# A transformer block on eight cores: PSUM banks moved from the ring of maxima to the ring of scores

## What was changed

The ring of scores gets the bank `DB` as a fourth. The ring of maxima products and change-of-halves work keeps three. The third query tile ("tile C") of the next queries is issued, copied and split one pair later, at position 22. The first product behind the attention loop that uses `DB` waits for the last exponential in place of the last piece of turn work in that bank.

```diff
-RING = 3
-TURN_BANKS = (SM, SM + 1, SM + 2, DB)
+SCORE_BANKS = (ST, ST + 1, ST + 2, DB)
+RING = len(SCORE_BANKS)
+TURN_BANKS = (SM, SM + 1, SM + 2)
...
 PE_AT = {"turn 2": -5, "turn 3": -1, "by feature 1": 5, "turn 4": 5, "by feature 2": 7, "project 0": 13,
-         "project 1": 13, "features 01": 19, "features 2": 20, "tile A": 21, "tile B": 21, "tile C": 21}
+         "project 1": 13, "features 01": 19, "features 2": 20, "tile A": 21, "tile B": 21, "tile C": 22}
 ACT_AT = {"round 0": 3, "round 1": 5, "round 2": 6, "features 0": 19, "features 1": 19, "features 2": 19,
-          "tile A": 21, "tile B": 21, "tile C": 21}
+          "tile A": 21, "tile B": 21, "tile C": 22}
 DVE_AT = {...
-          "lo 2": 21, "tile A": 21, "tile B": 21, "tile C": 21}
+          "lo 2": 21, "tile A": 21, "tile B": 21, "tile C": 22}
...
     def turn_wait(*turn):
 
         n = turn_of[turn] - len(TURN_BANKS)
-        if n >= 0:
-            return turn_done(n)
-        return (v_evac, 1) if turn_bank(*turn) == DB else None
-
-    def last_turn_in_db():
-
-        return turn_done(max(n for n in range(len(turns)) if TURN_BANKS[n % len(TURN_BANKS)] == DB))
+        return turn_done(n) if n >= 0 else None
 
     def scores_bank(i, pair):
-        return ST + (2 * i + pair) % RING
+        return SCORE_BANKS[(2 * i + pair) % RING]
...
-        free = last_turn_in_db()
+        free = (exp_done, 2 * SLOTS)
```

## What the kernel has to compute

```python
h1 = _ln(x, n1_g, n1_b)
x = _attn(h1, h1, q1, k1, v1, o1_w, o1_b, heads) + x
h2 = _ln(x, n2_g, n2_b)
x = _attn(h2, context, q2, k2, v2, o2_w, o2_b, heads) + x
h3 = _ln(x, n3_g, n3_b)
proj = h3 @ ff_w1 + ff_b1
a, g = jnp.split(proj, 2, axis=-1)
ff = a * jax.nn.gelu(g, approximate=False) @ ff_w2 + ff_b2
return ff + x
```

## Where the time went without the edit

| | before |
|---|---|
| time, median of 3 (all) | 285.59 us (292.13, 274.5, 285.59) |
| profiled execution, its own time | 273.49 us |
| its span, slowest core (all cores) | 271.8 us (266.5 to 271.8) |
| TensorE busy | 237.4 us, 87% |
| VectorE busy | 173.7 us, 64% |
| ScalarE busy | 161.5 us, 59% |
| GpSimd busy | 88.7 us, 33% |

### One profiled run, no edit

How to read it: one execution, slowest core, us unless ns; L and a number is a source line. 1 busy time by engine, 2 the same in 40 slices (tenths; PEclk the granted TensorE clock), 3 DMA queues, 4 the chain that set the end, 5 groups by cost and what they waited for, 6 DMA issues and landing times.

```text
span 271.8 us, 6571 instructions; the slowest of 8 cores (266.5 to 271.8 us)
## 1 busy us (share of the span) xinstructions
PE 237.4 (87%) x1895; PEld 172.8 (64%) x1895; DVE 173.7 (64%) x329; ACT 161.5 (59%) x310; POOL 88.7 (33%) x103
## 2 busy tenths in 40 slices
PE   0097998899999988989989899997899799999995
PEld 0085775555556574545655554654566799999994
DVE  6775377887889964798895396899700457432212
ACT  8375314888887568657786746779835355403321
POOL 7555700113040227011046902028010329533222
PEclk9999999999999999999999998999659799999999
DMA  6998924000110305300004108234140000010001
GB/s 153 266 347 278 368 101 106 11 23 25 22 48 3 118 5 165 119 20 3 2 23 155 34 2 266 79 111 145 30 132 2 0 2 0 2 48 2 2 1 48
DMA packets 12697, 22.21 MB, mean 82 GB/s; under 512 B 3656, under 2 KB 7192, under 8 KB 12664
## 3 DMA queue, kind: packets, MB, share of 16 engines
q1 hardware_dynamic: 11848, 19.57, 23.6%
q0 software_dynamic: 816, 2.23, 2.5%
HBM read 12.08 MB, written 1.74 MB: 51 GB/s over the span
## 4 chain that ended last, share of the span: by engine, by line
PE 72%; ACT 8%; issue 8%; DVE 5%; DMA 5%; ACTq 0%; SPq 0%; POOL 0%; DVEq 0%; POOLq 0%
PE ps L322 25%; PE ps L598 13%; PE ps L566 11%; PE ps L579 8%; PE ps L753 6%; ACT pr L829 4%; DMA wk2r<-wk 3%; DVE nm L1010 3%; PE ps L611 2%; PE ps L522 1%; PE ps L515 1%; DMA qs<-rows 1%; ACT onraw L847 1%; ACT rows L836 1%; PE ps L627 1%
## 5 line engine op out<-in xcount | busy, mean ns | idle before, releaser
L1010 DVE TENSOR_REDUCE nm<-ps 128x1 f32<-128x512 f32 x160 | 101.3, 682 | 25.9 <-PE ps L566 25.2
L829 ACT ACTIVATE pr<-ps 128x512 f32<-128x512 f32 x160 | 86.3, 601 | 24.3 <-PE ps L579 22.5
L579 PE MATMUL ps<-qs,ks 64*128 64x256 f32 x320 | 64.7, 317 | 6.7 <-ACT pr L829 5.5
L566 PE MATMUL ps<-ks,qs 63*128 63x512 f32 x160 | 61.3, 450 | 0.3
L579 PEld LDWEIGHTS ps<-qs,ks 64*128 64x128 f32 x320 | 44.7, 192 | 17.0 <-issue 16.2
L598 PE MATMUL ps<-pr,v 128*17 128x256 f32 x640 | 44.8, 401 | 0.0
L566 PEld LDWEIGHTS ps<-ks,qs 63*128 63x128 f32 x160 | 27.1, 185 | 21.0 <-issue 20.1
L322 PE MATMUL ps<-h,wah 128*128 128x256 f32 x200 | 39.1, 291 | 0.0
L322 PEld LDWEIGHTS ps<-h,wah 128*128 128x128 f32 x200 | 32.0, 198 | 0.8 <-issue 0.7
L927 ACT ACTIVATE gate<-ps,small_sb 128x256 f32<-128x256 f32 x20 | 9.4, 474 | 30.0 <-PE ps L322 30.0
L322 PE MATMUL ps<-h,wal 128*128 128x256 f32 x120 | 26.1, 286 | 0.0
(11 more groups left out here) (126 smaller groups left out, 347.6 us busy)
## 6 DMA issues: line engine op xcount, KB each, us to landing
war<-wa SPq DMA_DIRECT2D x6, 640.0 KB, 5.1
wbr<-wb SPq DMA_DIRECT2D x2, 800.0 KB, 6.6
outs<-onraw SPq DMA_DIRECT2D x8, 128.0 KB, 2.1
qs<-sq POOLq DMA_DIRECT2D x8, 128.0 KB, 2.3
wqk1r<-wqk SPq DMA_DIRECT2D x3, 320.0 KB, 10.1
qs<-sq SPq DMA_DIRECT2D x7, 128.0 KB, 2.4
ks<-sq_v SPq DMA_DIRECT2D x3, 256.0 KB, 5.0
ks<-sq_pr SPq DMA_DIRECT2D x3, 256.0 KB, 3.2
```

What stands on the lines that cost most here:

```text
L566: nc.tensor.matmul(ps[:, turn_bank("smax", i, qt), :], qs[rows_of(h, STACK), h // 2, toks], keys_of(p)[0][rows_of(h, STACK), h // 2, :], s ...
L579: ins = nc.tensor.matmul(ps[:, scores_bank(i, pair), (kt % 2) * HALF:(kt % 2) * HALF + HALF], keys_of(p)[0][rows_of(h, ROWS), h // 2, kt * ...
L829: nc.scalar.activation(pr_pairs[pair][:, i % ring, :, :].rearrange("p k n -> p (k n)"), ps[:, scores_bank(i, pair), :], ACT.Exp, scale=SCA ...
L1010: nc.vector.tensor_reduce(nm[:, G % 2, qt, row:row + 1], ps[:, turn_bank("smax", i, qt), :], AX_X, ALU.max, negate=True).then_inc(smax_use ...
```

## Measured

Change in run time: +6.0%.

| | before | changed |
|---|---|---|
| time, median (lowest to highest), 4 runs each | 281.0 us (274.5 to 292.13) | 291.77 us (291.26 to 292.52) |
| ratio to before, 95% interval | | 1.0595 [1.0516, 1.0673] |
| profiled execution, its own time | 273.49 us | 291.33 us |
| spans of the eight cores | 266.5 to 271.8 us | 286.1 to 289.6 us |
| median granted TensorE clock of the two dies | 0.973, 0.973 | 0.935, 0.934 |

The change made the kernel 6% slower. Some executions, of the kernel before above all, were disturbed on one die and are left out of the ratio, so the level to compare with 291.77 us is about 275 us and not the median of 281.0.

What follows compares the result with a forecast made beforehand. The prediction took the attention loop as the bound, with TensorE, VectorE and ScalarE in step. From 274 us, +5 for the lost turn bank and -2 for the fourth score bank gave 277 us, range 270 to 288.

Steps and rivals of the forecast that it cites:

- the likeliest case: Whole kernel: time within 2% of before, chance 0.54; faster by over 2% 0.13, slower by over 2% 0.33.
- The fourth score bank takes the wait for exponentials away: Attention loop: at most 5.5 us of TensorE's waits removed; about 2 us given back where ScalarE has extra work.
- In plain stretches one wait replaces another of equal length: Plain attention stretches: fourth maxima product waits for first reduction, scores go at about 70.1 against 70.04; counted 0.
- The 0.14 us of handing over: Plain stretch: time from the first reduction's end, about 69.83, to hand over, before the 0.12 us maxima product.
- There are about 48 pieces of VectorE work in which a reduction holds the chain: Over three halves, where VectorE also handles a query tile: perhaps 0.1 us each for one bank less, +5 us.
- The one row given for the step: Where VectorE has extra query-tile work: cited as a reduction holding the chain already with four banks.
- Issuing the third query tile one pair later: Tile at position 22 in the attention loop: claimed worth nearly nothing.
- the new condition on the last phase: Changed wait condition for the last phase: claimed worth nearly nothing.
- The range: Whole kernel: 270 to 288 us around 277, made wider upwards for the median of 285.59.

## Review

### Why the prediction was wrong

The prediction was 277 us with a range of 270 to 288 us, within 2% as the likeliest case. Measured were 291.77 us, 6% above before. The main cause is the bank taken from the ring of PSUM banks that maxima products and change-of-halves work fill in turn: with that ring at three and the scores left at three as well, the kernel was 7.3% slower. The reductions that hold those banks set how much of it shows: with every reduction shortened from 683 to 420 ns (the changed kernel against the kernel before, both so cut) only 1.9% of the 6% loss remained.

To say where the time went, the attention loop is divided by ScalarE's 20 copies of the outputs into 19 intervals. On cores at full clock they took 147.1 us in all before and about 157.8 us after the change.

- **The fourth score bank takes the wait for exponentials away, and is worth about 2 us.** Right. The idle time of the scores behind exponentials fell from 5.5 to 0.9 us. Taking that bank away again cost about 1.3% by the times, with intervals that overlap, and 2.2 us of the loop at full clock.
- **In plain stretches one wait replaces another of equal length, counted as 0.** The mechanism was right, in the order forecast: the fourth maxima product waits for the first reduction, 0.47 us idle, and the scores queue behind it. The size was a little off: the scores come 0.13 us later in such a block, and the plain intervals of a group grew by 0 to 0.5 us of about 6. The 0.14 us of handing over were as counted. But a reduction was counted as 0.62 us, a quarter of four in a row (2.48 us), and a bank is free only when the first one has ended, which took 0.70 us.
- **There are about 48 pieces of VectorE work in which a reduction holds the chain; one bank less costs perhaps 0.1 us at each, +5 us.** This is the step that failed. With three banks in either ring the loop at full clock was about 12.9 us longer than before, of which about 1 us may belong to the later query tile; so the term was nearer 12 than 5 us. The 0.1 us had no row behind it. The one row given for the step, a reduction on the chain of the kernel before at 77.19 us, was a wait for data: the transposes behind it read that reduction's result, and their bank was free already. It said nothing about the price of a bank.

  More than half of the net loss at full clock, 5.6 of 10.7 us, stands in three stretches where a half's outputs are turned back and projected: 11.5, 11.4 and 11.4 us became 13.3 us each. There a bank of three is asked for by a piece whose holder is a split or a reduction that stands late in VectorE's own list. Shorter reductions did little there: 12.4 us against 10.7 and 10.8 with the same cut before, so 1.6 us of the loss stayed in each of the two that can be compared, and with it a wait of a maxima product for the split of an output, up to 0.8 us. TensorE takes its matmuls in order, so a maxima product for a head seven slots ahead, which nobody needs yet, holds up the scores, outputs and transposes that VectorE and ScalarE are waiting for. Both engines wait longer for TensorE (42.2 against 25.9 us before reductions, 34.8 against 24.3 us before exponentials), while TensorE stands idle 12.7 us before its maxima products, against 0.3 us: the three now take turns where they overlapped. "TensorE: Matmul & The Clock Gate" in the Trainium skill, section "Step-by-step: what each phase is for", states that only weight loads are pulled ahead and that matmuls stay in program order. The trace agrees: the score product goes 0.12 us behind the maxima product that waited, with its own bank free.
- **The clock was left out altogether.** The median granted clock of the dies fell from 0.973 to 0.935 and 0.934. At the lower level the 16 matmuls of a projection took 4.13 us instead of 2.58. As a mean of the eight cores, clock as granted, the loop grew by 17.3 us, of which 10.7 us stand at full clock; the other 6.6 us are an estimate of what the lower clock added. It was a consequence and no cause of its own: with shorter reductions in the same ring of three banks the clock was 0.980 and 0.983. The Trainium skill, "TensorE: Matmul & The Clock Gate", section "A second HAM failure mode: psum-queue depth-cycling", tells of a kernel that cycles through PSUM banks, idles briefly between groups of matmuls, and so swings between the two levels of the clock. This case agrees in kind: on the slowest core the clock fell to 0.50 behind 4 us in which TensorE was busy for 3.40 us and no idle stretch was longer than 0.34 us.
- **Issuing the third query tile one pair later, and the new condition on the last phase, are worth nearly nothing.** Right by the times for the tile in the changed kernel: put back to its old position the kernel took 1.0584 times the time before, against 1.0595; at full clock the later tile costs about 1 us of the loop. In the kernel before, moved alone, it lengthened two stretches by 1 us each. The new condition wasn't tried by itself; the last three of the 19 intervals took 7.5, 5.2 and 4.8 us against 7.8, 6.0 and 4.8 before, so no loss shows next to it.
- **The range** was too narrow above: its upper end allowed for the spread of the times before, and not for a wait that brings the clock down with it.

### What to carry to other kernels

Moving a bank from one ring to another had little to gain here: the deeper ring could take away the idle time that its engine showed (5.5 us) and gave 2.2 us. The price on the other side was not read from any such figure: what stands in front of a wait in an in-order engine holds up everything behind it, for the other engines too. Look at the ring's mixed users, and ask of each piece whose bank it takes and how late that one's releaser stands in its own engine's list; in this kernel the costly stretches are those where the releasing engine carries extra work, and a plain stretch said little about them. Before a wait on the chain is used to price a bank, check in the kernel whether it waits for the bank or for the data. And where TensorE's waits grow, look at the granted clock of neighbouring stretches before giving a size: here it added some 6 us to the loop on top of about 11.

### What the runs showed of the hardware

In the first turn of the queries TensorE's clock went to 1.2 GHz for about 10 us on the slowest core (0.57, 0.50 and 0.65 in three stretches of 4 us). In the 4 us ahead of them it had been busy for 3.40 us, and its longest idle stretch was 0.34 us: no long pause came before the fall. The same kernel with reductions of 420 ns had a granted clock of 0.98 over its whole span.

VectorE's time for the 160 reductions fell from 101.3 to 60.9 us in the kernel before when each maximum was taken over 256 keys, and the kernel gained 2.9% [2.0, 3.7], about 8 us by the times. The loop of the profiled executions, as a mean of the eight cores, became 4.5 us shorter (150.1 to 145.6 us). So between 4.5 and 8 us of the 40 were on the path, although every one of these reductions is made several heads ahead of its use.
